# A seven-relation graph layer: a new static order on every engine, three and four load buffers, and block transfers begun by two engines

### What does this kernel compute?

```python
# x: (16, 512, 128), adj: (16, 512, 512), W: (7, 128 + 16, 128), W_edges: (7, 16), b: (512, 128), all float32
def layer(features, A1, A2, W, W_edges, b):          # called with A1 = A2 = adj
    eye = jnp.zeros_like(A1) + jnp.eye(N)
    shifted = jnp.roll(eye, 1, axis=0)
    A_fwd = [A1, A2, shifted]
    A = jnp.stack(A_fwd + [jnp.swapaxes(a, 1, 2) for a in A_fwd] + [eye], axis=0)
    HW = einsum('bnf,rfo->rbno', features, W[:, :F]) + einsum('rd,rdo->ro', W_edges, W[:, F:])[:, None, None, :]
    return jnp.max(einsum('rbnm,rbmo->rbno', A, HW), axis=0) + b
out = layernorm(x + layer(x, adj, adj, L0_gnn_W, L0_gnn_W_edges, L0_gnn_b), axis=-1)
```

### What was edited?

Every engine's list is written out anew, without a loop over pairs of graphs. What differs in the work itself:

- a and blocks have three buffers in place of two, x has four; x, a and blocks are asked for in that order at the start, bias behind graph 1.
- Two of the four block transfers of a graph are issued by ScalarE, two by SyncE.
- Nodes are dealt to chunks in pairs, so one transfer of a or x fills all 128 partitions of one chunk; before, one filled 32 partitions of all chunks.
- Chunk 0 of z and chunks 0 and 1 of y are plain float32 products; x_hi and x_lo lose chunk 0, VectorE has no at_lo left, GpSimd makes the two at_lo that remain and three a_lo in place of four.
- The four products of sum_rows with c_rows use 32 rows each, and stand ahead of the split products in their banks.
- GpSimd makes var_eps, neg_mean, rstd and shift; before, VectorE made var_eps and shift.

```diff
+WHOLE_Z, SPLIT_Z = (0,), (1, 2, 3)
+WHOLE_Y, SPLIT_Y = (0, 1), (2, 3)
+LATE = (1, 2, 3, 4)
+ON_SYNC, ON_SCALAR = (0, 1), (2, 3)
...
-    x_d = x.rearrange("g (q k c) f -> g q c k f", q=4, c=Q)
-    adj_d = adj.rearrange("g (q k c) m -> g q c k m", q=4, c=Q)
+    x_d = x.rearrange("g (h k e) f -> g k h e f", k=C, e=2)
+    adj_d = adj.rearrange("g (h k e) m -> g k h e m", k=C, e=2)
...
+        blocks = ring("blocks", 3, [P, NODES // Q, P])
+        a = ring("a", 3, [P, C, NODES])
+        xs = ring("xs", 4, [P, C, FEAT])
...
         # SyncE
-            four(xs[0], x_d[0], x_in[0])
-            four(a[0], adj_d[0], a_in[0])
-            four(blocks[0], blocks_d[0], blocks_in[0])
+            load_x(0)
+            load_a(0)
+            load_blocks(0)
             sp.dma_start(w[:], W[:, 0:FEAT, :].rearrange("r f o -> f r o")).then_inc(w_in, 16)
-            load(1, 1)                       # a, blocks, x
-            four(bias, bias_d, bias_in)
-            load(0, 2, after_first=True)
+            load_x(1)
+            load_a(1)
+            load_blocks(1)
+            for k in range(C):
+                sp.dma_start(bias[:, k, :], bias_d[k]).then_inc(bias_in, 16)
+            load_x(2)
+            load_a(2)
+            load_blocks(2)
+            for g in range(GRAPHS):
+                if g + 3 < GRAPHS:
+                    load_a(g + 3)
+                    load_blocks(g + 3)
+                    load_x(g + 3)
+                if g > 0:
+                    store(g - 1)
...
         # ScalarE
+            for g in range(1, GRAPHS):
+                more = g + 1 < GRAPHS
+                early = more and g + 1 not in LATE
+                if g in LATE:
+                    for k in range(C):
+                        split_at(g, k)
+                if early:
+                    for j in range(C):
+                        split_a(g + 1, j)
+                split_z(g)
+                if more:
+                    split_xt(g + 1)
+                if early:
+                    round_x(g + 1)
+                    split_at(g + 1, 0)
+                elif more:
+                    split_a(g + 1, 0)
+                spread_sums(g, (0, 1))
+                start_max(g)
+                spread_sums(g, (2, 3))
+                if early:
+                    split_at(g + 1, 1)
+                    split_at(g + 1, 2)
+                elif more:
+                    split_a(g + 1, 1)
+                    round_x(g + 1)
+                if g + 3 < GRAPHS:
+                    load_blocks(g + 3)
+                split_y(g)
+                if early:
+                    split_at(g + 1, 3)
+                elif more:
+                    split_a(g + 1, 2)
+                    split_a(g + 1, 3)
+                normalize(g - 1)
...
         # VectorE
+            for g in range(1, GRAPHS):
+                if g in LATE:
+                    for k in range(C):
+                        transpose_a(g, k)
+                if g + 1 < GRAPHS and g + 1 not in LATE:
+                    for k in range(C):
+                        transpose_a(g + 1, k)
+                split_z(g)
+                add_residual(g - 1)
+                statistics(g - 1)
+                mean_and_variance(g - 1)
+                if g + 1 < GRAPHS:
+                    split_xt(g + 1)
+                take_max(g, 1)
+                take_max(g, 2)
+                split_y(g)
+                for q in range(len(X_RELS), NR):
+                    take_max(g, q)
...
         # GpSimd
+            split_sums(0)
+            pool.wait_ge(bias_in, 64)
+            add_bias(0)
+            split_x(1)
+            for j in SPLIT_Z:
+                split_a(1, j)
+            add_bias(1)
+            for g in range(1, GRAPHS):
+                split_sums(g)
+                for k in SPLIT_Y:
+                    split_at(g, k)
+                if g + 1 < GRAPHS:
+                    split_a(g + 1, 1)
+                    split_x(g + 1)
+                    split_a(g + 1, 2)
+                scale_and_shift(g - 1)
+                if g + 1 < GRAPHS:
+                    split_a(g + 1, 3)
+                    add_bias(g + 1)
...
         # TensorE
+            def outer_sums(g):
+                pe.wait_ge(sum_rows_done, C * (g + 1))
+                pe.wait_ge(first_done, g + 1)
+                pe.wait_ge(max_done, maxima(g, len(X_RELS) - 1))
+                for n in range(len(OUTER)):
+                    rows = slice(n * Q, (n + 1) * Q)
+                    pe.matmul(rel_ps[n][:], c_rows[rows, :], sum_rows[rows, :], start=True, stop=False)
...
+            for g in range(1, GRAPHS):
+                z_products(g)
+                if g + 1 < GRAPHS:
+                    transpose_x(g + 1)
+                transpose_back(g - 1)
+                y_whole(g, WHOLE_Y, False)
+                transpose_sums(g)
+                x_relations(g)
+                y_split(g)
+                finish(g)                    # outer_sums, then the Z and the Y relations
```

More of the change, by code:

```diff
@@ L61, in sb, with ring @@
             return ctx.enter_context(nc.sbuf_tensor(name, shape, dt))
+        def ring(name, n, shape, dt=F32):
+            return [sb(f"{name}{i}", shape, dt) for i in range(n)]
         def bank(name):
@@ L86, in graph_layer @@
         zeros = sb("zeros", [P, 2 * C])
[L89 to L104, removed]
+        eps = sb("eps", [P, C])
+        blocks = ring("blocks", 3, [P, NODES // Q, P])
+        a = ring("a", 3, [P, C, NODES])
+        xs = ring("xs", 4, [P, C, FEAT])
+        at = ring("at", 2, [P, C, NODES])
+        a_hi = ring("a_hi", 2, [P, C, NODES], F32R)
+        a_lo = ring("a_lo", 2, [P, len(SPLIT_Z), NODES], F32R)
+        at_hi = ring("at_hi", 2, [P, C, NODES], F32R)
+        at_lo = ring("at_lo", 2, [P, len(SPLIT_Y), NODES], F32R)
+        x_hi = ring("x_hi", 2, [P, C - FIRST_SPLIT, FEAT], F32R)
+        x_lo = ring("x_lo", 2, [P, C - FIRST_SPLIT, FEAT], F32R)
+        xt_hi = ring("xt_hi", 2, [P, NODES], F32R)
+        xt_lo = ring("xt_lo", 2, [P, NODES], F32R)
+        xb = ring("xb", 2, [P, C, FEAT])
+        sums = ring("sums", 2, [P, 2 * C])
+        sum_parts = ring("sum_parts", 2, [P, P])
+        o = ring("o", 2, [P, C, OUT])
         sums_hi = sb("sums_hi", [P, 2 * C], F32R)
@@ L177, in graph_layer, with maxima, loads, a_loads @@
         block = ctx.enter_context(nc.Block())
+        def maxima(g, q):
+            return (NR - 1) * g + q
+        def loads(g, slots):
+            return 4 * 16 * (g // slots + 1)
+        def a_loads(g):
+            return loads(g, 3) - (64 if g % 3 == 0 else 0)
         def after(eng, s, value):
-            if not isinstance(value, int) or value > 0:
+            if value > 0:
                 eng.wait_ge(s, value)
[L184 to L191, removed]
@@ L193, in following, with in_chunks, chunks_of, rel_bank @@
-        def following(half, odd):
-            return (half + 1, 0) if odd else (half, 1)
+        def in_chunks(tile):
+            return tile[:].rearrange("p (h k e) -> p k h e", k=C, e=2)
+        def chunks_of(tile):
+            return tile[:].rearrange("p (k h e) -> p k h e", k=C, e=2)
+        def rel_bank(q):
+            return rel_ps[q if q < len(X_RELS) else q - len(X_RELS)]
         @block.sync
         def _(sp):
[L199 to L222, removed]
-            four(xs[0], x_d[0], x_in[0])
-            four(a[0], adj_d[0], a_in[0])
-            four(blocks[0], blocks_d[0], blocks_in[0])
-            sp.dma_start(w[:], W[:, 0:FEAT, :].rearrange("r f o -> f r o")).then_inc(w_in, 16)
-            load(1, 1)
-            four(bias, bias_d, bias_in)
-            load(0, 2, after_first=True)
[L231 to L239, removed]
@@ new lines, in load_a, with load_blocks @@
+            def load_a(g):
+                after(sp, a_hi_done, C * (g - 2))
+                after(sp, a_lo_done, len(SPLIT_Z) * (g - 3))
+                after(sp, z_mm, g - 2)
+                for j in range(C):
+                    sp.dma_start(a[g % 3][:, j, :], adj_d[g][j]).then_inc(a_in[g % 3] if g else a0_in[j], 16)
+            def load_blocks(g):
+                after(sp, at_tr, C * (g - 2))
+                for q in ON_SYNC:
+                    sp.dma_start(blocks[g % 3][q * Q:(q + 1) * Q], blocks_d[g][q]).then_inc(blocks_in[g % 3], 16)
@@ new lines, in load_x, with store @@
+            def load_x(g):
+                after(sp, x_lo_done, g - 4)
+                after(sp, xt_tr, g - 3)
+                after(sp, xb_done, g - 3)
+                after(sp, y_mm, g - 3)
+                for k in range(C):
+                    sp.dma_start(xs[g % 4][:, k, :], x_d[g][k]).then_inc(x_in[g % 4], 16)
+            def store(g):
+                sp.wait_ge(o_done, C * (g + 1))
+                for k in range(C):
+                    sp.dma_start(out_d[g][k], o[g % 2][:, k, :]).then_inc(stored[g % 2], 16)
@@ L249, in _, with load_blocks, split_a, split_at @@
         def _(act):
-            def split_a(half, odd, j):
```

(180 more changed lines are left out.)

417 lines of the change are left out of this document (106 added, 311 removed).

### What did one profiled run look like?

The page is one execution under the profiler, slowest core; times in us unless marked ns, Lnnn a source line. Parts: engine busy times, 40 slices in busy tenths (PEclk is TensorE's granted clock), DMA queues, the critical chain, the costliest instruction groups (busy, mean ns, idle before and its releaser), DMA issues.

```text
span 246.8 us, 4859 instructions
## 1 busy us (share of the span) xinstructions
PE 214.6 (87%) x934; PEld 160.8 (65%) x934; DVE 207.2 (84%) x428; ACT 165.8 (67%) x463; POOL 181.0 (73%) x192
## 2 busy tenths in 40 slices
PE   0398099799999999999999999999999999999930
PEld 0154068468686878787787778787878687877820
DVE  0226268899999999999999999999999999999761
ACT  2227262978869696859694969687885969593601
POOL 3001388797969899969898898989996989796110
PEclk9999869999999999999999999999999999999995
DMA  6999999998999998999999998999899999701011
GB/s 136 191 214 200 195 206 193 201 166 190 186 223 187 213 207 180 195 223 198 169 216 201 222 192 197 201 217 206 184 186 229 189 202 195 130 0 43 3 44 42
DMA packets 63015, 43.01 MB, mean 174 GB/s; under 512 B 4192, under 2 KB 54752, under 8 KB 63008
## 3 DMA queue, kind: packets, MB, share of 16 engines
q1 hardware_dynamic: 62880, 42.68, 93.5%
q0 software_dynamic: 128, 0.26, 0.5%
HBM read 38.73 MB, written 4.19 MB: 174 GB/s over the span
## 4 chain that ended last, share of the span: by engine, by line
PE 38%; SPq 20%; DMA 12%; issue 11%; DVE 8%; ACT 7%; POOLq 0%; DVEq 0%; ACTq 0%
SPq L202 17%; DMA xs<-in_x_dram 8%; PE rel_ps L657 6%; DMA blocks<-in_adj_dram 5%; PE rel_ps L658 4%; PE rel_ps L659 4%; PE y_ps L657 3%; DVE best L422 3%; PE y_ps L659 3%; PE y_ps L658 3%; PE z_ps L658 3%; PE z_ps L659 3%; PE z_ps L657 3%; PE rel_ps L741 2%; ACT a_hi L257 2%
## 5 line engine op out<-in xcount | busy, mean ns | idle before, releaser
L550 POOL TENSOR_TENSOR a_lo<-a,a_hi 128x512 fp32r<-128x512 f32 x60 | 76.3, 1293 | 1.6 <-ACT a_hi L257 1.6
L375 DVE STREAM_TRANSPOSE at<-blocks 128x512 f32<-128x512 f32 x64 | 44.0, 692 | 14.3 <-DMA blocks<-in_adj_dram 14.3
L267 ACT ACTIVATE at_hi<-at 128x512 fp32r<-128x512 f32 x64 | 40.9, 640 | 2.9 <-DVE at L375 2.9
L257 ACT ACTIVATE a_hi<-a 128x512 fp32r<-128x512 f32 x64 | 39.5, 617 | 4.8 <-DMA a<-in_adj_dram 4.8
L557 POOL TENSOR_TENSOR at_lo<-at,at_hi 128x512 fp32r<-128x512 f32 x30 | 38.2, 1295 | 1.4 <-ACT at_hi L267 1.4
L564 POOL TENSOR_TENSOR x_lo<-xs,x_hi 128x512 fp32r<-128x512 f32 x15 | 21.2, 1415 | 21.3 <-ACT x_hi L277 21.3
L277 ACT ACTIVATE x_hi<-xs 128x512 fp32r<-128x512 f32 x15 | 9.5, 632 | 39.8 <-DMA xs<-in_x_dram 39.8
L425 DVE TENSOR_TENSOR best<-rel_ps,best 128x512 f32<-128x512 f32 x48 | 32.9, 685 | 2.8 <-PE rel_ps L741 1.6
L285 ACT ACTIVATE o<-t,shift,rstd 128x128 f32<-128x128 f32 x62 | 25.7, 483 | 12.9 <-DVE shift L468 12.6
L594 POOL TENSOR_TENSOR rstd<-var_eps,neg_half 128x4 f32<-128x4 f32 x16 | 16.3, 1021 | 14.1 <-DVE var_eps L462 14.1
L657 PE MATMUL y_ps<-at_hi,x_hi 128*128 128x512 f32 x60 | 26.3, 438 | 0.0
(11 more groups left out here) (74 smaller groups left out, 510.2 us busy)
## 6 DMA issues: line engine op xcount, KB each, us to landing
a<-in_adj_dram SPq DMA_DIRECT2D x64, 256.0 KB, 4.8
blocks<-in_adj_dram SPq DMA_DIRECT2D x64, 256.0 KB, 8.3
xs<-in_x_dram SPq DMA_DIRECT2D x64, 64.0 KB, 6.1
out_dram<-o SPq DMA_DIRECT2D x64, 64.0 KB, 2.7
w<-in_w_dram SPq DMA_DIRECT2D x1, 448.0 KB, 10.8
bias<-in_b_dram SPq DMA_DIRECT2D x4, 64.0 KB, 5.8
tables<-in_tables_dram POOLq DMA_DIRECT2D x1, 194.5 KB, 4.0
w_edge<-in_w_dram POOLq DMA_DIRECT2D x1, 56.0 KB, 5.4
```

Source lines behind the costliest of these rows:

```text
L257: act.activation(a_hi[odd][:, j, :], a[odd][:, j, :], ACT.Copy, accum_out=sums[odd][:, j:j + 1]).then_inc(a_hi_done, 1)
L267: act.activation(at_hi[odd][:, k, :], at[odd][:, k, :], ACT.Copy, accum_out=sums[odd][:, C + k:C + k + 1]).then_inc(at_hi_done, 1)
L375: dve.transpose(at[odd][:, k, :], blocks[odd][:, :, k * Q:(k + 1) * Q]).then_inc(at_tr, 1)
L550: pool.tensor_tensor(a_lo[odd][:, j, :], a[odd][:, j, :], a_hi[odd][:, j, :].bitcast(F32), ALU.subtract).then_inc(a_lo_done, 1)
```

### What were the times without the change?

| what | us |
|---|---|
| time, median of 3 runs (lowest to highest) | 248.24 (247.47 to 248.75) |
| the profiled execution: span from the first to the last instruction | 246.8 |
| busy: TensorE / VectorE / GpSimd / ScalarE | 214.6 / 207.2 / 181.0 / 165.8 |
| TensorE busy in the windows 0 to 8, 8 to 20, 20 to 34 | 1.09, 8.63, 6.93 |
| TensorE busy in the windows 215 to 225, 225 to 235, 235 to 247 | 9.77, 10.00, 1.66 |
| TensorE's granted clock, 20 to 34 and 60 to 90 (share of full) | 0.82, 1.00 |
| moved by DMA: 63,015 packets, of these 54,752 of 512 B to 2 KB | 43.01 MB |
| the queue of SyncE: issuing four a, blocks and x loads (at 122 to 131 us) | 1.85, 1.97, 4.20 |
| issue to landing, median: a, blocks, x | 4.8, 8.3, 6.1 |

### Faster or slower?

Run time went down by 4.3%.

The changed kernel took 237.96 us (median of 4 runs, 236.55 to 238.57) against 248.5 us in the same session: a ratio of 0.9574, 95% interval 0.9534 to 0.9614. The profiled execution spans 236.4 us, where the one of before spanned 246.8. Where runs of one kernel lie more than 1.5% apart, its ratio is taken from the fast ones.

A forecast was written before the change was run, and what follows sets the result against it. TensorE sets the pace: 30 + 15 x 12.75 + 12 is 233 us, with 1.4 us between span and time; transfers at 205 GB/s, bounding the kernel, raise that to about 240. It settled on 237 us, 228 to 247 in 8 cases of 10.

The forecast's parts named there:

- The start: Asking for x ahead of adjacency and blocks starts graph 1's products near 30 us, 8 us less, on the path.
- The transfers: 43 MB at 205 GB/s take 210 us; last stores, two graphs' work and the tail follow, giving about 240 us.
- 233 us: TensorE's sum for the whole kernel: 30 us start, 15 graphs of 12.75 us, 12 us tail.
- The step of a graph: From graph 1's products on, TensorE sets the pace; a graph takes 12.75 us, where it took 13.1.
- Plain products in place of split ones: On TensorE, three chunks going from split (0.69 us for three products) to plain (0.93) add 0.7 us a graph.
- The four 32-row outer products: On TensorE, replacing four 128-row outer products, they return up to 0.7 us a graph if they overlap.
- the stalls that went: VectorE loses two at_lo subtractions and two small operations, so its in-order stalls of TensorE, about 0.4 us a graph, mostly go.
- the two graphs that the prediction read: Two consecutive graphs before the change: 13.42 and 12.87 us, with TensorE busy for 13.09 and 12.79.
- The way to lose: ScalarE held up by block transfers in its queue, outer products not overlapping: 13.8 us a graph, about 251 us.

### Why was the prediction right?

**The time and its main cause.** 237 us was forecast, 228 to 247, and 237.96 was measured. The kernel became faster because its first steps get their data sooner and because, from graph 5 on, TensorE never waits. Graph 1's products start at 29.98 us in place of 38.23, since the transfers move 250 to 300 GB/s early on in place of 190 to 215; after graph 4 a graph takes 12.52 us in place of 13.05. About 3.6 us of that are given back while graphs 1 to 4 are worked on. With loads 32 partitions wide again (and runs of 32 nodes) the kernel took 250 us, all of the gain lost, though most later steps kept their 12.52 us.

**The start: right time, wrong reason.** The prediction put graph 1's first product near 30 us because its x is asked for earlier; it came at 29.98. But with the old order of requests and the old place of x's transposes on TensorE the kernel took 237.36 us, nothing lost. The faster transfers did it, in two parts. A load of a or x now fills 128 partitions from 64 runs of two nodes, and half the block loads go through ScalarE's queue; with all of them through SyncE the kernel took 242.77 us, and the rate from 34 to 48 us fell from 276 to 198 GB/s. A third load buffer alone does not do it, since the runs that lost the rate had it too. The Trainium skill, "SBUF — State Buffer", section "Door 1: The DMA port swizzle", has it that 32 partitions reach only 8 of 16 ports and that a transfer over all 128 reaches 16. The 204 GB/s with 32-partition loads (in runs of 32) and 276 with 128 (in runs of two) agree with its direction; no run here shows the ports, or what the width does with the runs unchanged.

**The transfers: the step that failed.** The prediction raised its 233 us, for TensorE alone, to 240 for the transfers and settled on 237; it took the 200 GB/s that they moved (205 in its sum) as the most that they can. That rate went with the shape of the loads and the one queue. In the changed kernel the loads were over soon after 190 us (226 GB/s from 185 to 190 us, 2 from 195 to 200), some 30 us before TensorE's last product. What took the span above 233 us, to 236.4, was in its place the late order, in which graphs 1 to 4 have their transposes and roundings of the adjacency in their own step and not one step ahead: these took 14.35, 14.00, 13.63 and 16.55 us, 8.45 us more than four steps of 12.52, of which some 1.3 us came with a lower clock (the 16.55 had 0.90 of full; at full clock that step took 15.24 in another run). With only graph 1 in that order the kernel took 234.78 us. The late order was no term of the sum, and the time added for the transfers stood where it would have: the time is closer than the reasoning, by luck.

**The step of a graph: right.** 12.75 us was forecast for a graph and 12.52 is what undisturbed steps take. Plain products in place of split ones cost TensorE 0.5 us a graph (two of them 1.71 to 1.72 us, so 0.86 each against 0.69, three a graph) where 0.7 was said. The four 32-row outer products do overlap: the products behind them start 0.43 to 0.44 us after they do, so 0.5 of 0.92 us comes back, where up to 0.7 was said. These two cancel, and what is left of the gain must be the stalls that went, 0.53 us a graph where 0.4 was said (TensorE's idle time in the two graphs that the prediction read is 0.33 and 0.08 us, so the 0.4 was not read from them). That they went because VectorE lost work is supported from the other side: two idle subtractions a graph at the end of VectorE's list, 2.85 us of its time, made most steps 14.0 to 14.9 us and the kernel 269.53 us. They slowed GpSimd's subtractions as well, 1.72 us in place of 1.29; a smaller load, or one elsewhere in the list, was not tried.

**The way to lose: did not come.** ScalarE was to be held up by the block transfers in its queue. In the steps of 12.52 us TensorE waits for nobody, and ScalarE is busy for 10.4 us of each.

### What carries over to other kernels?

A transfer rate read in a kernel's profile, as the 200 GB/s here, can be the rate of its loads' shape and queues, and no limit of the chip: before a bound is set by it, see how many partitions each load fills and into how many runs it is cut. A reordering that pays in the steady steps can lose as much where it is started up, so count the time step by step, from one fixed operation to the next, before the sum is believed. Work on an engine that looks less busy may still be what the list of another waits for; take it away, or double it, and see.

### What did the runs show of the hardware?

- How busy the DMA engines are goes with the number of runs in a load's outer dimension: with 128-partition loads of 64, 16, 8 and 4 runs the engines' share between 10 and 16 us was 1.19, 1.18, 0.78 and 0.38, the rate 247, 211, 179 and 119 GB/s, and the kernel took 237.96, 242.72, 287.9 and 403.49 us. The Trainium skill, "DMA: Bandwidth & Descriptors", section "Why a DMA increments its semaphore by 16 and not by 1", says that the engines of a transfer are the largest number up to 16 that divides the slowest dimension of both sides. The shares agree in direction (16, 16, 8 and 4 engines for a and x; the block loads are not touched); the difference between 64 and 16 runs it leaves open.
- A VectorE subtraction of two SBUF tensors took 0.683 us at the shortest, and two in a row beside a GpSimd one 3.02. The Trainium skill, "SBUF — State Buffer", section "Who interferes with whom", says that a VectorE instruction with two SBUF inputs contends with GpSimd's reads; this agrees. In the kernel before, var_eps and shift, 512 numbers each, took VectorE 0.70 and 0.73 us on average and 0.17 and 0.15 at the shortest; on GpSimd after the change they take 0.2.
